# A graph network's edge sum: the zero writes of a body issued behind the eighth block write of the next body

**Profiler page.** One profiled execution on the slowest core, in us unless ns is written; L12 is line 12 of the kernel. 1 busy time (PEld: TensorE's weight loads), 2 busy tenths in 40 slices (PEclk: granted clock), 3 DMA queues, 4 the chain that ended last, 5 costly groups with the idle time before them and its releaser, 6 DMA issues.

```text
span 1756.9 us, 60480 instructions
## 1 busy us (share of the span) xinstructions
PE 1671.6 (95%) x14853; PEld 1584.3 (90%) x14853; DVE 1324.5 (75%) x3881; ACT 1073.1 (61%) x3479; POOL 1172.5 (67%) x1482
## 2 busy tenths in 40 slices
PE   7887899999999999999999999999899999999995
PEld 4687899999999999999999999999799999999953
DVE  7874676767677777777777777777489989898857
ACT  1444455555555555555555555555488888888876
POOL 1565677777777777777777777777655555555536
PEclk9898999999999999999999999999899999999998
DMA  6388778777777777767766667777699999999922
GB/s 161 114 278 280 245 250 261 263 253 244 244 245 228 223 225 225 222 214 222 221 216 211 217 219 223 228 225 225 191 294 298 300 301 301 304 301 302 297 65 71
DMA packets 166151, 413.21 MB, mean 235 GB/s; under 512 B 28533, under 2 KB 43813, under 8 KB 163896
## 3 DMA queue, kind: packets, MB, share of 16 engines
q1 hardware_dynamic: 103824, 234.69, 43.1%
q0 software_dynamic: 54608, 174.58, 30.3%
q10 hardware_dynamic: 7689, 3.60, 1.1%
HBM read 234.52 MB, written 178.23 MB: 235 GB/s over the span
## 4 chain that ended last, share of the span: by engine, by line
PE 75%; DMA 10%; issue 4%; ACT 3%; POOL 3%; DVE 1%; POOLq 1%; ACTq 0%; SPq 0%; DVEq 0%
PE ps L1229 45%; PE ps L1301 23%; DMA buckets<-arena,index 6%; DMA arena<-in_feats 4%; PE ps L1187 2%; PE ps L1200 2%; PE ps L1240 1%; POOL buckets L522 1%; DMA buckets<-arena,direct_at 1%; ACT arena L1084 1%; PE ps L1191 1%; ACT arena L1086 1%; ACT arena L1014 1%; ACT reach L969 0%; POOL xn L594 0%
## 5 line engine op out<-in xcount | busy, mean ns | idle before, releaser
L1229 PE MATMUL ps<-arena 128*120 128x129 f32 x9084 | 1053.7, 275 | 2.2 <-DVE arena L803 2.1
L1229 PEld LDWEIGHTS ps<-arena 128*120 128x120 f32 x9084 | 1028.4, 184 | 4.6 <-DVE arena L803 2.5
L522 POOL DMA_INDIRECT buckets<-arena,index x757 | 783.9, 1035 | 261.2 <-issue 154.7
L803 DVE TENSOR_SCALAR arena<-slot_no,slot_f 128x360 f32<-128x360 f16 x1514 | 555.5, 419 | 258.6 <-PE ps L1229 228.1
L1014 ACT ACTIVATE arena<-ps 120x387 f32<-120x387 f32 x757 | 372.9, 493 | 367.3 <-PE ps L1229 290.7
L1301 PE MATMUL ps<-mark,members 128*128 128x128 f32 x3648 | 412.6, 276 | 8.7 <-ACT mark L1115 7.1
L1301 PEld LDWEIGHTS ps<-mark,members 128*128 128x128 f32 x3648 | 410.7, 193 | 10.6 <-issue 10.0
L847 DVE TENSOR_SCALAR mark<-node_no,members 128x128 f32<-128x128 f16 x1368 | 361.9, 331 | 56.4 <-DMA members<-buckets 47.7
L564 POOL TENSOR_TENSOR sums<-sums,staged 128x128 f32 x456 | 224.9, 493 | 198.7 <-ACT staged L1103 109.2
L969 ACT ACTIVATE reach<-block_no,arena 128x128 f16<-128x128 f16 x806 | 316.1, 393 | 0.7 <-PE ps L1240 0.7
L1109 ACT ACTIVATE apart<-node_no,members 128x128 f32<-128x128 f16 x456 | 181.2, 397 | 33.3 <-DMA members<-buckets 24.5
(11 more groups left out here) (169 smaller groups left out, 626.3 us busy)
## 6 DMA issues: line engine op xcount, KB each, us to landing
members<-buckets SPq DMA_DIRECT2D x456, 258.0 KB, 3.6
arena<-in_feats SPq DMA_DIRECT2D x201, 516.0 KB, 4.7
buckets<-arena,index POOLq DMA_INDIRECT x757
xn<-in_x ACTq DMA_DIRECT2D x1, 2800.0 KB
arena<-in_xT SPq DMA_DIRECT2D x11, 250.0 KB, 4.1
out_rows<-xn SPq DMA_DIRECT2D x11, 224.0 KB
buckets<-arena,direct_at POOLq DMA_INDIRECT x98, 2.3
arena<-in_src SPq DMA_DIRECT2D x1, 805.5 KB
```

The lines of the kernel that those rows point to most:

```text
L522: pool.indirect_dma_start(units, bass.IndirectOffsetOnAxis(ap=index[0:SLOTS, s, b:b + 1], axis=0), rows[0:SLOTS, o, :], None).then_inc(sca ...
L803: dve.tensor_scalar(perm[0:TP, b, t, :], slot_no[0:TP, :, :].rearrange("p r b -> p (r b)"), slot_f[0:TP, s, b * TPB + t:b * TPB + t + 1], ...
L1229: mm = pe.matmul(ps[0:SLOTS, MOVED + b, r * ROWF:(r + 1) * ROWF], perm[0:TP, b, t, r * SLOTS:(r + 1) * SLOTS], feat[0:TP, s, b * TPB + t, ...
```

**Starting point.**

- median of 3 runs: 1762.06 us (1759.19 to 1765.44)
- profiled execution: its time, its span: 1758.64 us, 1756.9 us
- mean granted TensorE clock: 0.978 of full speed
- busy: TensorE matmuls, VectorE, ScalarE, GpSimd: 1671.6, 1324.5, 1073.1, 1172.5 us
- L1229, matmuls that permute the edges: 9084, 1053.7 us busy
- L522, block writes: 757, 783.9 us busy on GpSimd
- L507, zero writes: 17, the first at 92.0 us, the last at 501.5 us
- chain that ended last: TensorE 75%, DMA 10%, issue 4%, ScalarE 3%, GpSimd 3%

**Task.**

```python
def ref(x, edge_index, edge_features, global_feat, W_c, b_c, W1, b1, W2, b2, W3, b3):
    row = edge_index[0]                                   # src, in no order
    edge_aggr = jnp.zeros((n, 128)).at[row].add(edge_features)
    combined = jnp.concatenate([x, edge_aggr, global_expand], axis=-1) @ W_c + b_c
    h = jax.nn.softplus(combined @ W1 + b1)
    h = jax.nn.softplus(h @ W2 + b2)
    return h @ W3 + b3

out = layernorm(x + ref(x, [src, dst], edge_attr_128, ...))
```

**Patch.** GpSimd no longer issues a body's zero write behind that body's direct pair. It issues it in the next body, behind the eighth block write (`k == STREAMS - 1`), so that the seven block writes that are left of that body and its direct pair follow it in the queue. The loops over the bodies shift by one. ScalarE copies the next addresses at the end of a body, not behind its ninth batch; the copy still waits until the zero write before has landed. Number and size of all writes stay as they were.

```diff
--- before.py
+++ after.py
@@ -534,21 +534,20 @@
                         units, bass.IndirectOffsetOnAxis(ap=direct_at[0:TP, t:t + 1], axis=0),
                         feat[0:TP, XS - 1, (CB - 1) * TPB + t, :], None).then_inc(direct_landed, 16)
 
-            def scatter_body(i):
+            def scatter_body(i, zeros):
                 for k in range(BODY - 1):
                     scatter(i, k)
+                    if zeros and k == STREAMS - 1:
+                        fill(i - 1, zeros)
                 scatter_direct(i)
 
-            scatter_body(0)
-            fill(0, SPT * QR)
-            with pool.Fori(1, SPARES) as i:
-                scatter_body(i)
-                fill(i, SPT * QR)
-            with pool.Fori(SPARES, FILLS) as i:
-                scatter_body(i)
-                fill(i, PIECE)
-            with pool.Fori(FILLS, DIRECTS) as i:
-                scatter_body(i)
+            scatter_body(0, 0)
+            with pool.Fori(1, SPARES + 1) as i:
+                scatter_body(i, SPT * QR)
+            with pool.Fori(SPARES + 1, FILLS + 1) as i:
+                scatter_body(i, PIECE)
+            with pool.Fori(FILLS + 1, DIRECTS) as i:
+                scatter_body(i, 0)
             for g in range(DIRECTS * BODY, NBAT):
                 scatter(0, g)
 
@@ -1047,8 +1046,7 @@
             with act.Fori(1, FILLS) as i:
                 for k in range(BODY):
                     take(i, k)
-                    if k == 2 * CB:
-                        take_fill(i)
+                take_fill(i)
             with act.Fori(FILLS, BODIES - 1) as i:
                 for k in range(BODY):
                     take(i, k)
```

**Predicted.** TensorE was taken to set the pace except where the zero writes run. 8 us from the large bodies plus 8 us from the small, nothing added on GpSimd, gave 16 us: 1746 us, range 1730 to 1765 us.

**Outcome.** New time over old: 0.9938, so faster.

| | before | after |
|---|---|---|
| median | 1763.22 us (6 runs, 1759.19 to 1765.44) | 1752.51 us (6 runs, 1746.82 to 1754.99) |
| ratio to before | | 0.9938, 95% interval 0.9919 to 0.9956 |
| profiled execution: its time, its span | 1758.64, 1756.9 us | 1746.82, 1745.1 us |
| mean granted TensorE clock | 0.978 | 0.983 |
| busy: TensorE matmuls | 1671.6 us | 1667.2 us |

What follows compares the result with a forecast made beforehand.

Steps and rivals of the forecast that it cites:

- The load gets short again: Large bodies: the fourth feature buffer's reload, 13.11 us beside the zeros, should be back near 5 us.
- A large body shrinks from 30.1 to 28 us, 2 us four times: Four large-write bodies: zeros and surrounding transfers 21 to 22 us, with load and way round 28 us; gives back 8 us.
- The direct pair comes late, behind zeros and seven block writes, and might stretch the large bodies to 33 us: Strongest way to slower: late pair in four large bodies, about 12 us more each, 1774 us; chance of slower 0.13.
- ScalarE's wait for the zeros falls together with the wait for a row buffer that a block write behind the zeros still holds: At a body's end: ScalarE's new wait for the zeros coincides with its wait for the ninth row buffer; no separate size given.
- The small writes have spare room behind the eighth block write, 0.6 us each: Thirteen small-write bodies: some 0.6 us of idle and slow time back in each, 8 us.

**Why the forecast of a faster kernel was right, and where half of it failed.**

The prediction was 1746 us, faster by 16 us: 8 us from the four bodies with a large zero write (3.17 MB) and 8 us from the thirteen with a small one (1.06 MB). Measured were 1752.51 us, faster by 10.7 us (ratio 0.9938, 0.9919 to 0.9956).

**The main cause** is the four large bodies: 30.0 us each before, 27.5 us after, 10.1 us in all. With only the large writes moved the kernel took 0.9944 of the time before (0.9927 to 0.9962), with only the small ones 0.9988 (0.9978 to 0.9999). A body ends with the direct pair, two indirect writes that read one feature buffer and so release it for its reload. Before, the zeros were issued directly behind that pair, so the reload ran beside them and landed after 12.6 to 13.1 us; ScalarE stood waiting for it 7.2 us in the first body and 8.0 to 8.6 us in each of the others (25.2 us in these three). After, that load takes 4.3 us in the median of four (3.9 to 5.2 us), the wait for it is 0.3 us in three bodies, and ScalarE waits 5 us a body for the zeros and the block writes behind them. Of the 10.1 us, 6.5 us are idle time of TensorE (18.5 us of 119.9 before, 12.0 us of 109.8 after). The other 3.6 us are busy time. About 1.7 us of it is only work that falls outside: the four intervals before hold 879 matmuls, those after 864. About 1.9 us are matmuls that run faster (113.2 ns each against 115.4), at a granted clock of 0.94 where it was 0.89 in three of the four bodies; in these bodies the clock stood lower where TensorE had been idle longer (4.7 to 5.1 us in a body at 0.89, 2.3 to 3.7 us at 0.94).

**The load gets short again** (near 5 us): right, 4.3 us in the median.

**A large body shrinks from 30.1 to 28 us, 2 us four times:** nearly right in size, 27.5 us and 2.5 us, but not by the chain that it was added up from. The 28 us were the zeros and the transfers around them at 275 GB/s, and then the load and the way round (and 6.2 MB at that rate are 22.5 us, not 21 to 22). In the trace after, the chain does not pass through the pair and the load. The first block write behind the zeros lands 11.6 to 13.0 us after its issue, ScalarE can then fill that write's row buffer again, and TensorE works some 13 us with hardly a gap up to the next zero write. That two different chains come out within a microsecond is in part luck.

**The direct pair comes late, behind zeros and seven block writes, and might stretch the large bodies to 33 us:** the first half was seen, the second wasn't. In one large body after the change the second write of the pair is issued at 143.62 us and the load that waits for it at 150.64 us, 7.0 us later, where it was 2.6 us before (119.85 and 122.44 us); but the load is so short that ScalarE, which uses the buffer at 154.71 us, does not wait. That is only just in time: the load lands at 154.5 us. With the large writes directly ahead of the pair, the load waited out the zeros as well, the bodies took 30.9 us, and the kernel was slower than before (1.002, 1.0007 to 1.0032). So what has to be kept short is the whole way from the pair's issue to the load's landing: 15.2 to 15.7 us before, 10.1 to 11.7 us after.

The Trainium skill, DMA: Bandwidth & Descriptors, section "Issuing engines are not separate DMA queues", says that transfers issued by different engines run on the same 16 DMA engines and interleave. The traces agree: beside zeros from GpSimd a load from SyncE took 13.11 us, without them 4.76 us. The Trainium skill, on the same page, section "Two DMAs through the same engine are not ordered", says that descriptors of one queue on one engine start in order; that too fits: behind the zeros in one queue the pair took 8.6 us to land where it takes 2.4 us.

**ScalarE's wait for the zeros falls together with the wait for a row buffer that a block write behind the zeros still holds:** right. With the addresses copied so late that this wait went, the kernel took 0.9942 (0.9921 to 0.9962), no less, and the row copies waited 17.3 us for block writes in three bodies where zeros and block writes had cost 15.0 us.

**The small writes have spare room behind the eighth block write, 0.6 us each:** this is the step that failed, and with it 8 of the 16 us. Their bodies took 24.13 us before and 24.23 us after, and with only the small writes moved the kernel was faster by about 2 us at the median. The argument saw that an 8.02 us block write behind the zeros held a row buffer at the start of a body, and took that wait to go. But the ring of eight row buffers, which ScalarE fills and the block writes empty, turns over every eight batches wherever one stands in the body: behind the eighth block write it is the ninth that lands late, 7.95 us after its issue at the last small write. ScalarE waited 63.2 us in these bodies before (44.4 for loads, 18.8 for block writes) and 65.2 us after (28.7, 16.4, and 20.1 for the zeros), and TensorE waited 10.8 us for ScalarE before and 9.9 us after. "The path behind the new place has room" should have been checked against the same ring that had none at the old place.

**What stays open:** why the eighth block write is the better place than the fourth. With the zeros behind the fourth the load is clear of them too (waits for it under 1 us), yet the kernel took 0.9975 (0.9961 to 0.9988), and one large body of the trace took 30.8 us: its zeros landed after 16.0 us, where those of the other three took 11.9 to 12.1 us, and ScalarE waited 8.0 us for a block write behind them. That the load is clear of the zeros is thus not enough. What held those zeros up is not known. What a large body would take without its zeros was not tried, since the sums would then read rows that nothing had written.

**What to carry to other kernels.**

A bulk transfer that nobody waits for delayed here what stood behind it in its queue (a pair from 2.4 to 8.6 us) and beside it on the DMA engines (a load from 4.8 to 13.1 us); so place it where the next transfers with a deadline have most time left, and count the whole chain from issue to the consumer, with its queueing. When a wait is taken away, look whether the same ring of buffers brings it back at the new place: moving the small writes changed the names of the waits (63.2 against 65.2 us), not their sum. A gain per body should be priced for each kind of body by the wait that would go, not by how much longer the body is: the small bodies are 1.2 us longer than bodies without zeros (24.1 against 22.9 us), and moving their writes gave none of it back.

**What had not been expected of the hardware.**

The load beside the zeros did not get an even share: without them it takes 3.9 to 5.2 us, beside a transfer of six times its size 12.6 to 13.1 us, about as long as the zeros themselves (11.7 us from their issue at 131.73 us to ScalarE's copy at 143.46 us that waits for them). While one such load ran before the change (122.44 to 135.55 us), the software queue with the zeros had 80.1% of the time of the DMA engines and the hardware queue with the loads 17.8% (packets, MB, share):

```profile
q0 software_dynamic: 306, 3.67, 80.1%
q1 hardware_dynamic: 249, 0.96, 17.8%
```

And the order of a few transfers was worth TensorE clock: the matmuls of a large body took 25.3 us at a granted clock of 0.89 (mean of the last three bodies before, with 4.9 us of idle time each) and 24.5 us at 0.94 (mean of the four after, with 3.0 us). These means hide two levels. In the body from 121.2 us before, TensorE stands still for 5.1 us once, and the clock then is at 0.50 (1.2 GHz) for 6.8 us and at 1.00 (2.4 GHz) otherwise; in the body from 131.7 us after it stands still for 2.3 us, and the clock is at 0.50 for 3.4 us. The idle time of a body alone does not settle its clock: with the addresses copied later, a body with 3.5 us of idle time had a mean of 0.88. Before and then after, with the columns of the first view:

```profile
121.20:135.30 14.10, 11.23 (x104) 10.70 (x103) 9.07 (x24) 3.44 (x11) 8.19 (x8) 1.00 0.91 326
135.30:142.10 6.80, 4.52 (x23) 4.19 (x24) 1.12 (x2) 3.68 (x13) 3.91 (x4) 0.50 0.84 302
142.10:151.20 9.10, 9.10 (x91) 8.93 (x90) 6.99 (x18) 5.74 (x19) 6.03 (x7) 1.00 0.56 171
```

```profile
146.20:149.60 3.40, 3.40 (x17) 3.18 (x18) 0.00 (x0) 1.24 (x5) 2.79 (x3) 0.50 0.83 213
```
